# Attention of layers 2 and 3 with plain fp32 scores, and a new order of the work on all five engines

### Which function is being tuned?

```python
# L2_xattn and L3_xattn: 32 heads of width 8, 128 queries, 128 keys per batch row
q = rope((layernorm(x) @ Wq).reshape(b, n, 32, 8))
k, v = split(ctx @ Wkv);  k = rope(k)
w = softmax(einsum('bqhd,bkhd->bhqk', q, k) / sqrt(8))
x = x + einsum('bhqk,bkhd->bqhd', w, v) @ Wout + bout
# between the two: L2_ffn
h = layernorm(x); scale = max(abs(h)) / 127; qi = clip(round(h / scale))
x = x + (qi @ weight.T) * scale * w_scale + bias
# after layer 3: L3_ffn, 16 experts plus a shared one (the L3 stage of the trace)
```

### Which lines change?

The scores of layers 2 and 3 take one plain fp32 matmul where there were three fp32r ones (layer 1, which shares the function, keeps its three). With that the low parts of queries and keys and their masked copies are gone. The engines' orders in the loop of layers 2 and 3 are written anew: the shift by the maxima is a call of its own (`pe_shift`), the output projection, int8 layer and norm of item 0 stand up to one step earlier, two copies of the turned activation move from ScalarE to VectorE (`dve_A`), many of the filling matmuls are dropped, step 12 gets its scores in a call of its own, and the low parts of the six weight pieces move from VectorE to GpSimd. The diff, cut to its core; of the four loops only the added lines are shown, the old ones are in the kernel above:

```diff
@@ -1096,8 +1096,14 @@
         xT = [sb(f"xT{p}", [P, KC, P]) for p in range(2)]
         qr = [sb(f"qr{p}", [P, DM]) for p in range(2)]
         ctx, kr = c.ctx, c.kr
-        qh, ql, kh, kl = ([sb(f"{n}{p}", [P, KC, P], F32R) for p in range(2)] for n in ("qh", "ql", "kh", "kl"))
-        kbh, kbl, qbh, qbl = ([sb(f"{n}{p}", [P, KC, HG, P], F32R) for p in range(2)] for n in ("kbh", "kbl", "qbh", "qbl"))
+        split = F32R if L1 else F32
+        twos = lambda names, shape, dt: ([sb(f"{n}{p}", shape, dt) for p in range(2)] for n in names)
+        qh, kh = twos(("qh", "kh"), [P, KC, P], split)
+        kbh, qbh = twos(("kbh", "qbh"), [P, KC, HG, P], split)
+        if L1:
+            ql, kl = twos(("ql", "kl"), [P, KC, P], F32R)
+            kbl, qbl = twos(("kbl", "qbl"), [P, KC, HG, P], F32R)
+        DIAG = KC * (2 if L1 else 1)
         mxp = sb("mxp", [P, P])
         mb = [sb(f"mb{p}", [P, P], F32R) for p in range(2)]
...
@@ -1344,17 +1351,20 @@
             wait(pool, s_source, j + 1)
             wait(pool, s_used, (j - 1) * SP)
-            for dst, src in ((diag_h, high), (diag_l, low)):
+            for dst, src in ((diag_h, high), (diag_l, low))[0:DIAG // KC]:
                 nc.gpsimd.tensor_tensor(dst[j % 2][:, k], bc(src[j % 2][:].bitcast(F32)[:, k, :], 1, HG), bc(mask[:], 2, P),
                                         ALU.mult).then_inc(s_done, 1)
         def pool_KB(pool, j, k):
-            pool_diagonal(pool, j, k, s_kl, s_s, s_kb, kh, kl, kbh, kbl)
+            if L1:
+                pool_diagonal(pool, j, k, s_kl, s_s, s_kb, kh, kl, kbh, kbl)
+            else:
+                pool_diagonal(pool, j, k, s_kh, s_s, s_kb, kh, None, kbh, None)
         def pool_QB(pool, j, k):
-            pool_diagonal(pool, j, k, s_ql, s_e, s_qb, qh, ql, qbh, qbl)
+            pool_diagonal(pool, j, k, s_qh, s_e, s_qb, qh, None, qbh, None)
...
@@ -1398,6 +1408,12 @@
             wait(act, s_q, j - 1)
             nc.scalar.copy(xT[j % 2][:], abank(j).rearrange("p (k n) -> p k n", k=KC)).then_inc(s_xT, 1)
+        def dve_A(dve, j):
+            wait(dve, s_xt, j + 1)
+            wait(dve, s_q, j - 1)
+            nc.vector.tensor_copy(xT[j % 2][:], abank(j).rearrange("p (k n) -> p k n", k=KC)).then_inc(s_xT, 1)
...
@@ -1454,14 +1473,15 @@
                 if ms == 2 * SP:
                     wait(pe, s_kc, 2)
                 p = j % 2
                 made.append([(psS, g, slice((r + g) * RT, (r + g + 1) * RT), k, i, a, z)
-                             for i, (a, z) in enumerate(((qh[p], kbh[p]), (ql[p], kbh[p]), (qh[p], kbl[p]))) for g in range(2)])
+                             for i, (a, z) in enumerate(((qh[p], kbh[p]), (ql[p], kbh[p]), (qh[p], kbl[p])) if L1 else ((qh[p], kbh[p]),))
+                             for g in range(2)])
             if me is not None:
                 j, s, k, r = where(me)
                 if s == 0 or r == 0:
...
@@ -1469,29 +1489,36 @@
                         wait(pe, s_qbh, j * KC + k + 1)
                         wait(pe, s_qbl, j * KC + k + 1)
                     else:
-                        wait(pe, s_qb, j * 2 * KC + 2 * (k + 1))
-                    wait(pe, s_kl, j + 1)
+                        wait(pe, s_qb, j * DIAG + k + 1)
+                    wait(pe, s_kl if L1 else s_kh, j + 1)
                 wait(pe, s_ex, me)
                 if me == 2 * SP:
                     wait(pe, s_vc, 2)
                 p = j % 2
                 made.append([(psE, g, slice((r + g) * RT, (r + g + 1) * RT), k, i, a, z)
-                             for i, (a, z) in enumerate(((kh[p], qbh[p]), (kh[p], qbl[p]), (kl[p], qbh[p]))) for g in range(2)])
-            for i in range(3):
+                             for i, (a, z) in enumerate(((kh[p], qbh[p]), (kh[p], qbl[p]), (kl[p], qbh[p])) if L1 else ((kh[p], qbh[p]),))
+                             for g in range(2)])
+            passes = 3 if L1 else 1
+            for i in range(passes):
                 for steps in made:
                     for bank, g, rows, k, _, a, z in steps[2 * i:2 * i + 2]:
                         last = nc.tensor.matmul(bank[:, g * HG:(g + 1) * HG, :], a[rows, k, :], z[rows, k],
-                                                start=i == 0, stop=i == 2)
-                    if i == 2 and steps[0][0] is psS:
+                                                start=i == 0, stop=i == passes - 1)
+                    if i == passes - 1 and steps[0][0] is psS:
                         last.then_inc(s_s, 1)
-            if me is not None:
-                wait(pe, s_mb, me + 1)
-                for i in range(HG):
-                    for g in range(2):
-                        rows = slice((r + g) * RT, (r + g + 1) * RT)
-                        last = nc.tensor.matmul(psE[:, g * HG + i, :], sel[rows, i, :], mb[me % 2][rows], start=False, stop=True,
-                                                skip_group_check=True)
-                last.then_inc(s_e, 1)
+            if L1 and me is not None:
+                pe_shift(pe, me)
+        def pe_shift(pe, me):
+            r = where(me)[3]
+            wait(pe, s_mb, me + 1)
+            for i in range(HG):
+                for g in range(2):
+                    rows = slice((r + g) * RT, (r + g + 1) * RT)
+                    last = nc.tensor.matmul(psE[:, g * HG + i, :], sel[rows, i, :], mb[me % 2][rows], start=False, stop=True,
+                                            skip_group_check=True)
+            last.then_inc(s_e, 1)
...
@@ -1509,8 +1536,8 @@
         def pe_TM(pe, m):
             wait(pe, s_mb, m)
-            wait(pe, s_kh if L1 else s_kl, made_tk[0])
-            c.pe_keep_clock(psT[:], 2 if L1 else {0: 5, 1: 3, 8: 5}.get(m, 2))
+            wait(pe, s_kh, made_tk[0])
+            c.pe_keep_clock(psT[:], 2 if L1 else {0: 5, 3: 0, 6: 0, 7: 0, 8: 0, 10: 0, 11: 0, 12: 4}.get(m, 2))
             wait(pe, s_mx, (m + 1) * ND)
             nc.tensor.transpose(psT[:, 0:P], mxp[:], c.ident[:]).then_inc(s_mt, 1)
...
@@ -1708,7 +1741,7 @@
         def ring_pieces(m):
-            steps = [0, 1, 2, 2, 2] if L1 else [2, 6, 11, 12, 13, 14]
+            steps = [0, 1, 2, 2, 2] if L1 else [1, 3, 8, 10, 12, 13]
             return [j for j in range(ring.early) if steps[j] == m]
...
@@ -1745,76 +1778,78 @@  @block.tensor
+                for m in range(0 if L1 else M):
+                    if m == 4:
+                        pe_O(pe, 3)
+                    pe_scores(pe, ms=m + 1 if m not in (7, 11, 15) else None, me=m)
+                    if m == 5:
+                        pe_TO(pe, 0)
+                    pe_shift(pe, m)
+                    if m == 0:
+                        pe_TK(pe, 1)
+                    if m == 7:
+                        pe_A(pe, 2)
+                        pe_K(pe, 3)
+                    if m == 10:
+                        pe_A(pe, 3)
+                    if m == 14:
+                        pe_TO(pe, 2)
+                    if m not in (0, 4, 8):
+                        pe_O(pe, m - 1)
+                    if m == 1:
+                        pe_TQ(pe, 1)
+                    if m == 2:
+                        pe_K(pe, 2)
+                    if m == 4:
+                        pe_turn_back(pe, 4)
+                        pe_TK(pe, 2)
+                    elif m not in (7, 14, 15):
+                        pe_turn_back(pe, m - 1)
+                    if m == 5:
+                        pe_Y(pe, 0)
+                    if m == 6:
+                        pe_V(pe, 2)
+                        pe_8a(pe, 0)
+                        pe_8b(pe, 0)
+                    if m == 7:
+                        pe_Q(pe, 2)
+                        pe_O(pe, 7)
+                        pe_turn_back(pe, 8)
+                        pe_V(pe, 3)
+                        pe_TQ(pe, 2)
+                        pe_scores(pe, ms=8)
+                        pe_TO(pe, 1)
+                        pe_Y(pe, 1)
+                    if m == 8:
+                        pe_TK(pe, 3)
+                    if m == 9:
+                        pe_8a(pe, 1)
+                        pe_8b(pe, 1)
+                    if m == 10:
+                        pe_Q(pe, 3)
+                    if m == 11:
+                        pe_TQ(pe, 3)
+                        pe_scores(pe, ms=12)
+                    if m == 15:
+                        pe_turn_back(pe, 13)
+                        pe_Y(pe, 2)
+                    else:
+                        pe_TM(pe, m + 1)
...
@@ -1824,9 +1859,10 @@
                 else:
+                    c.pe_keep_clock(nowhere, 4)
+                pe_TO(pe, NI - 1)
+                if not L1:
                     inp.pe_turn(pe, 0, tbank)
-                    c.pe_keep_clock(nowhere, 3)
-                pe_TO(pe, NI - 1)
                 c.pe_keep_clock(nowhere, 2)
                 pe_Y(pe, NI - 1)
...
@@ -1863,73 +1898,66 @@  @block.vector
+                for m in range(0 if L1 else M - 1):
+                    if m == 6:
```

(185 more changed lines are left out.)

92 lines of the change are left out of this document (5 added, 87 removed).

### What did one profiled run look like?

The page is one execution under the profiler, slowest core; times in us unless marked ns, Lnnn a source line. Parts: engine busy times, 40 slices in busy tenths (PEclk is TensorE's granted clock), DMA queues, the critical chain, the costliest instruction groups (busy, mean ns, idle before and its releaser), DMA issues. The chain is left out here.

```text
span 346.9 us, 7092 instructions; the slowest of 8 cores (343.7 to 346.9 us)
## 1 busy us (share of the span) xinstructions
PE 309.9 (89%) x2488; PEld 246.8 (71%) x2506; DVE 259.9 (75%) x568; ACT 176.3 (51%) x390; POOL 174.1 (50%) x177
## 2 busy tenths in 40 slices
PE   6898799989979988989898989789989899899994
PEld 2576699986778746749798888546655566479994
DVE  3668788894699589975499995666688767469986
ACT  1565677652463658627766534125452355445631
POOL 1199805280453569111434975489824750166850
PEclk9899999999999999999999999999999999999999
DMA  7868601563000093015154000380000000360000
GB/s 175 251 183 250 155 12 47 227 176 105 2 2 1 1 281 143 3 58 217 39 220 154 1 2 0 105 306 2 3 3 0 2 2 2 102 251 13 1 2 30
DMA packets 12094, 30.60 MB, mean 88 GB/s; under 512 B 4118, under 2 KB 7963, under 8 KB 10140
## 3 DMA queue, kind: packets, MB, share of 16 engines
q1 hardware_dynamic: 12060, 30.16, 27.4%
HBM read 29.89 MB, written 0.26 MB: 87 GB/s over the span
## 5 line engine op out<-in xcount | busy, mean ns | idle before, releaser
L129 DVE TENSOR_TENSOR moe_wl<-moe_raw,moe_wh 128x768 fp32r<-128x768 f32 x39 | 42.9, 1105 | 8.0 <-ACT moe_wh L121 8.0
L121 ACT CAST moe_wh<-moe_raw 128x768 fp32r<-128x768 f32 x47 | 39.1, 839 | 6.4 <-PE L1moe_psY L2474 6.4
L2398 POOL TENSOR_TENSOR L1moe_hl<-L1moe_hf,L1moe_hh 128x256 fp32r<-128x256 f32 (+1 forms) x24 | 20.2, 842 | 30.8 <-ACT L1moe_hh L2777 30.3
L1528 ACT ACTIVATE L_pT<-L_psE 128x1024 f32<-128x1024 f32 x20 | 20.5, 1024 | 27.6 <-PE L_psE L1492 27.6
L1507 DVE TENSOR_REDUCE L_mxp<-L_psS 128x8 f32<-128x1024 f32 (+2 forms) x24 | 24.7, 1040 | 6.1 <-PE L_psS L1483 5.9
L547 POOL TENSOR_TENSOR moe_wl<-moe_raw,moe_wh 128x1024 fp32r<-128x1024 f32 x9 | 21.5, 2387 | 10.7 <-ACT moe_wh L537 10.0
L2458 PE MATMUL L1moe_psGU<-L1in_xh,moe_wh 128*128 128x256 f32 (+1 forms) x96 | 20.0, 290 | 4.2 <-issue 2.7
L537 POOL CAST moe_wh<-moe_raw 128x1024 fp32r<-128x1024 f32 x9 | 11.7, 1311 | 19.7 <-PE l_psY L704 19.7
L129 POOL TENSOR_TENSOR moe_wl<-moe_raw,moe_wh 128x768 fp32r<-128x768 f32 x10 | 18.5, 1847 | 2.8 <-DVE L3moe_hl L2398 2.5
L2458 PE MATMUL L1moe_psGU<-L1in_xh,moe_wl 128*128 128x256 f32 (+1 forms) x96 | 19.1, 280 | 0.0
L2458 PE MATMUL L1moe_psGU<-L1in_xl,moe_wh 128*128 128x256 f32 (+1 forms) x96 | 18.9, 280 | 0.0
(11 more groups left out here) (485 smaller groups left out, 1045.4 us busy)
## 6 DMA issues: line engine op xcount, KB each, us to landing
moe_raw<-in_L_pack SPq DMA_DIRECT2D x15, 1152.0 KB, 8.1
moe_raw<-in_L_attn SPq DMA_DIRECT2D x12, 512.0 KB, 6.9
moe_raw<-in_L_pack SPq DMA_DIRECT2D x2, 768.0 KB, 5.6
x<-in_x SPq DMA_DIRECT2D x1, 256.0 KB, 3.4
w_L1q<-in_L_xattn_Wq SPq DMA_DIRECT2D x1, 256.0 KB
w_L1d<-in_L_xattn_Wkv_dca SPq DMA_DIRECT2D x1, 256.0 KB
w_L1o<-in_L_xattn_Wo SPq DMA_DIRECT2D x1, 256.0 KB
w_L2q<-in_L_xattn_Wq SPq DMA_DIRECT2D x1, 256.0 KB
```

The costliest lines, as they stand in the source:

```text
L121: copy(self.c.wh[:, s], self.c.raw[:, s]).then_inc(self.s_hi, 1)
L129: ops.tensor_tensor(self.c.wl[:, s], self.c.raw[:, s], self.c.wh[:, s].bitcast(F32), ALU.subtract).then_inc(self.s_lo, 1)
L1528: nc.scalar.activation(pT[m % 2][:], psE[:], ACT.Exp, scale=SCALE).then_inc(s_ex, 1)
L2398: ops.tensor_tensor(hl[u % SETS][ch][0:rows, :], hf[m % NB][0:rows, :], hh[u % SETS][ch][0:rows, :].bitcast(F32), ALU.subtract).then_inc(s ...
```

### How fast was the old version?

| what | value |
|---|---|
| measured time, median of 3 runs | 347.35 us (347.24 to 348.45) |
| profiled execution, span of its slowest core | 346.9 us (cores from 343.7 to 346.9) |
| busy over the span | PE 309.9 us, DVE 259.9, ACT 176.3, POOL 174.1 |
| granted TensorE clock, mean | 0.995 on the slowest core |
| layers 2 and 3 on the slowest core | from 220.4 us to 298.5 us |
| instruction groups from 218 to 303 us | 57 short bf16 matmuls with the operand `nothing` into this stage's banks (380 ns each); 16 score maxima of 1222 ns |
| starts of the 16 score maxima, us | 227.34, 230.26, 234.07, 236.84, 239.97, 243.28, 245.85, 251.03, 264.16, 267.78, 271.71, 276.73, 279.45, 282.76, 285.69, 288.40 |

### What did the forecast say?

No engine is full in layers 2 and 3; a chain through all of them sets the pace. Scores +1.5, VectorE work -4, change of layers -3, loop end -1.5 sum to -7 us: 340.4 us, between 335 and 347.

### What happened to the run time?

Run time went up by 1.2%.

The changed kernel takes 352.28 us (median of 4 runs, 350.67 at the lowest) against 347.3 us before. The ratio of the two is 1.0121, with a 95% interval of 1.0086 to 1.0156: slower by about 4 us, where 7 us less were forecast.

A forecast was written before the change was run, and what follows sets the result against it.

The forecast's parts named there:

- strongest way to a slower kernel: Scores on TensorE: row groups no longer overlap, about 1.8 us instead of 0.85 per step, 356 us; chance of slower 0.12.
- 4.5 us of gain: Loop of layers 2 and 3: 3 us off between the layers and 1.5 us off at the loop's end.
- 3 us were forecast: Between the layers: item 0's int8 end to item 2's first maximum 7.3 to 5.3 us, chain ahead about 1 us sooner.
- The forecast 1.5 us at the end of the stage: Loop end: step 15's transpose freed of a projection, last projection ahead of the FFN's copies, 1.5 us gained.
- 0.1 was forecast: Plain fp32 scores, row groups side by side: about 0.1 us more per step, 1.5 us over the loop.
- 4 us forecast: VectorE: low parts and six ring pieces go; about half of these 9 us stand in the chain, 4 us off.

### Why was the prediction wrong?

The prediction gave 340.4 us, 7 us less than before. The kernel became 1.2% slower, by about 4 us (a ratio of 1.0121 to the kernel before, which takes 347.3 us). The stage of layers 2 and 3 grew from 78.2 to 82.4 us, and this comes in three parts: the clock 2.0 us, the order of work 1.3 us, the scores 0.8 us.

**The clock, 2.0 us, the largest part and missed by the prediction.** It took the dropped filling matmuls (short products on nothing that keep TensorE streaming) for a gain and gave the clock no price. Without them TensorE's granted clock falls from 1.00 to 0.50 in the change of layers, for 3.4 to 10.2 us, and the products there take twice as long (2.08 us instead of 1.03 for four instructions of 256 columns). With twelve fillers put back into the changed kernel the clock stays at 1.00, and the stage takes 80.3 us on every core, 2.0 us less in the median and 3.0 us less on the cores that had lost most. With the fillers taken out of the kernel before instead, nothing else changed, that kernel goes from about 347.6 to 349.4 us, and on the cores whose clock held at the change of layers the gap there shortens by 0.25 us only: that is what dropping them gained. The Trainium skill, in "TensorE: Matmul & The Clock Gate", section "What's actually happening", names 1.2 and 2.4 GHz as the two states of TensorE's clock; the traces of this stage agree, with 0.50 and 1.00 in whole stretches. The prediction's strongest way to a slower kernel, that the fp32 instructions of the four row groups would wait for each other, did not happen.

**The order of work, 1.3 us lost where 4.5 us of gain were forecast.** This is the stage of the changed kernel with fillers (80.34 us) against that of the old order with the same fp32 scores (79.00 us). The new order takes in the move of six ring pieces from VectorE to GpSimd, which no run shows by itself.
- At the change of layers 3 us were forecast: the stretch from the end of item 0's int8 layer to item 2's first maximum was to shrink from 7.3 to 5.3 us, and the chain ahead of it to start 1 us sooner. The start came 1.2 us sooner. The stretch did not shrink: it takes 7.7 us with fillers and 8.2 to 10.5 us in the changed kernel; what holds it at 7.7 wasn't taken apart. The maxima of the steps 7 and 8 are 10.68 us apart instead of 13.14 because item 0's int8 work now stands ahead of the first of them, and the gap from step 6 to 7 pays for it (6.77 us instead of 5.20). Counted from the start of the stage, item 2's first maximum comes at 43.0 us with fillers, against 43.7 in the kernel before and 44.7 in the old order with the same scores.
- Those 1.7 us are lost again on the other item. Its projection and int8 layer now come behind the next scores, and its queries are there 14.6 us behind the maximum of step 8 instead of 11.8. The scores of step 12 wait for them in a call of their own: from step 11 to 12 it takes 5.93 us instead of 2.90, and from 8 to 12 2.35 us more in all. The steps 12 to 15 are 0.8 us shorter.
- The forecast 1.5 us at the end of the stage was a loss. From the last maximum to the next stage it takes 11.9 us instead of 10.2 before (10.4 with the scores alone changed). The order in which ScalarE's last copies stand puts a table load of 1.28 us last, 0.8 us behind the residual sum; with the old order of the last instructions put back alone, the end is 0.6 us shorter. An earlier projection of item 2 gives the end 0.4 us and costs the steps ahead of it 0.6, so it isn't the cause. The rest of the longer end wasn't taken apart.

On the table load, the Trainium skill, "ScalarE: Activation LUTs", section "What ACT_TABLE_LOAD costs", gives about 1283 ns for the load itself; the trace has 1.28 us.

**The scores, 0.8 us net.** Plain fp32 matmuls in four row groups do run side by side, as forecast. From the first matmul to the maximum they take 1.18 us instead of 0.99, so 0.19 us more per step where 0.1 was forecast. With the scores alone changed, in the old order, the kernel took 348.0 us, a ratio of 1.0011 to the kernel before (0.9987 to 1.0035), and its stage 79.0 us instead of 78.2.

**The work taken off VectorE, 4 us forecast: about 1.8 us of it are seen.** Eight subtractions of 0.42 us and six ring pieces of 0.95 us were counted at about half. For the subtractions that came out: with them gone and the scores the only other change the stage is longer by 0.8 us, while 14 double steps (with scores for both the maxima and the exponential) at 0.19 us cost 2.7 us, so the subtractions and the copies they waited for gave back about 1.8 us (an estimate from these two numbers). What the ring pieces gave, no run shows alone; whatever it is, the loss of 1.3 us by the new order stands after it. In the changed kernel seven of the fifteen gaps between maxima are 2.7 to 2.9 us, and 2.7 is what scores (1.18), maximum (1.23) and transpose with its waits add up to, so that less other work on VectorE gives nothing in these.

The sum over the stage: 2.0 (clock) + 1.3 (order) + 0.8 (scores) = 4.2 us, with rounding.

### What carries over to other kernels?

Matmuls on nothing that fill TensorE's waits are part of the timing: before removing one, find the waits in the stretch, and read the granted clock per stretch and per core afterwards, since the mean over the span (0.98 here) hides a fall to 0.50. When two items share one loop, count both chains: a shorter gap for the first is worth only what the second doesn't pay back, so sum the intervals up to the point where both have passed. At the end of a stage look at every engine's last instruction, a table load on ScalarE among them.

### What did the runs show of the hardware that was not expected?

- The clock fell although TensorE was not idle for long at a time. In the 4 us right ahead of the fall it had been busy for 2.6 to 2.8 us on all eight cores of the changed kernel, and its longest wait there was 0.83 us. In the kernel before without those fillers it had been busy for 3.0 of 4 us ahead of the falls around 250 us. The kernel before with its fillers shows 3.05 of 4 us in one stretch (254 to 258 us) and stays at 1.00, so these shares don't tell the two apart. Cores that run the same program in one execution lost between 0.5 and 3 us.
- A stretch can hold more than one fall. With the fillers around the change of layers taken out of the kernel before, four cores fell around 250 us, and all eight between 262 and 265 us.
- Four row groups of plain fp32 scores (512 columns each) hold the maximum back by only 0.19 us more than three fp32r passes. The small shift matmuls behind them, eight of 128 columns, spread over 0.96 us instead of 0.55; they start while the second half of the scores is at work on the row groups, which is the likely reason.
- The ring's low parts take GpSimd 1.81 us a piece where VectorE took 0.95. No chain waited for them in the changed kernel: the last one ended at 292.8 us, and the next stage began at 303.2.
